# A rounding step moved from VectorE to ScalarE, and products of four groups in one GpSimd operation

**Trace summary.** How to read it: one execution, slowest core, us unless ns; L and a number is a source line. 1 busy time by engine, 2 the same in 40 slices (tenths; PEclk the granted TensorE clock), 3 DMA queues, 4 the chain that set the end, 5 groups by cost and what they waited for, 6 DMA issues and landing times.

```text
span 324.6 us, 3995 instructions
## 1 busy us (share of the span) xinstructions
PE 256.1 (79%) x1158; PEld 126.7 (39%) x1158; DVE 298.3 (92%) x329; ACT 244.4 (75%) x527; POOL 261.1 (80%) x147
## 2 busy tenths in 40 slices
PE   2675987658963997978897979879793959887994
PEld 1122322114421434524453434434441436335793
DVE  3869997999999999999999999999999799998973
ACT  2468878766886689698979987988888496657574
POOL 0076777479639999899999999999999988996771
PEclk9959997988997799999999999999999799999899
DMA  2690571920083002820083207410561000100003
GB/s 40 149 213 30 125 170 28 207 56 0 18 195 81 2 1 53 186 60 26 2 178 81 65 3 161 98 32 2 123 137 32 3 0 0 32 4 0 0 11 87
DMA packets 19261, 21.85 MB, mean 67 GB/s; under 512 B 6112, under 2 KB 15144, under 8 KB 19240
## 3 DMA queue, kind: packets, MB, share of 16 engines
q1 hardware_dynamic: 18520, 21.05, 28.6%
q10 hardware_dynamic: 720, 0.56, 0.9%
HBM read 2.72 MB, written 2.10 MB: 15 GB/s over the span
## 4 chain that ended last, share of the span: by engine, by line
POOL 38%; DVE 20%; issue 16%; PE 12%; ACT 8%; SPq 4%; DMA 2%; DVEq 0%; POOLq 0%; ACTq 0%
POOL product L905 18%; DVE states L1186 7%; DVE db L1166 7%; POOL qh_norm L952 5%; POOL qh_magic L932 4%; POOL qh_norm L927 3%; SPq L514 3%; ACT ps_decay L574 2%; DVE dt_rep L1186 2%; POOL qx_norm L938 2%; POOL qx_magic L932 1%; POOL qx_norm L927 1%; POOL dtx L913 1%; PE ps_f L1578 1%; POOL xq L946 1%
## 5 line engine op out<-in xcount | busy, mean ns | idle before, releaser
L905 POOL TENSOR_TENSOR product<-states,c_rep 128x1024 f32<-128x1024 f32 x59 | 128.1, 2187 | 18.6 <-DVE states L1186 18.1
L574 ACT ACTIVATE ps_decay<-dt_rep,aneg 128x512 f32<-128x512 f32 x128 | 86.9, 691 | 25.9 <-DVE states L1186 20.2
L1186 DVE TENSOR_TENSOR_SCAN states<-ps_decay,db 128x512 f32<-128x512 f32 x64 | 74.9, 1201 | 0.3
L1166 DVE SCALAR_TENSOR_TENSOR db<-ps_b,bbc_rep,dt_rep 128x2048 f32<-128x2048 f32 x31 | 72.0, 2324 | 0.8 <-PE ps_b L1530 0.8
L1186 DVE TENSOR_TENSOR_SCAN states<-ps_decay,states,db 128x512 f32<-128x512 f32 x54 | 66.6, 1260 | 1.8 <-ACT ps_decay L574 1.8
L1524 PE MATMUL ps_prep<-u_feat,wbc_rep 128*128 128x512 f32 x56 | 32.8, 669 | 11.4 <-ACT c_rep L650 11.3
L1530 PE MATMUL ps_b<-u_feat,wbc_rep 128*128 128x512 f32 x64 | 35.8, 642 | 5.4 <-DVE db L1166 5.2
L564 ACT ACT_TABLE_LOAD x26 | 33.4, 1283 | 0.5
L1488 PE MATMUL ps_y<-product,gather 128*32 128x512 f32 x248 | 33.5, 634 | 0.0
L1572 PE MATMUL ps_f<-gate_t,xq_t 128*128 128x352 f32 x48 | 18.4, 509 | 8.2 <-ACT hidden L657 7.0
L650 ACT ACTIVATE c_rep<-ps_prep,bbc_rep 128x512 f32<-128x512 f32 x28 | 19.2, 686 | 5.3 <-PE ps_prep L1524 5.1
(11 more groups left out here) (256 smaller groups left out, 495.5 us busy)
## 6 DMA issues: line engine op xcount, KB each, us to landing
dt_rep<-dtx SPq DMA_DIRECT2D x124, 128.0 KB, 2.4
x_tok<-in_L_attn_x SPq DMA_DIRECT2D x8, 256.0 KB, 3.0
out<-y_out SPq DMA_DIRECT2D x7, 256.0 KB, 2.3
dt_rep<-dtx ACTq DMA_DIRECT2D x4, 128.0 KB, 3.7
out<-y_out SPq DMA_DIRECT2D x2, 128.0 KB, 1.8
hidden<-in_L_ffn_w_down SPq DMA_DIRECT2D x1, 176.0 KB, 3.5
x_feat<-in_L_attn_x SPq DMA_DIRECT2D x8, 0.5 KB, 2.2
hidden<-in_L_ffn_w_gate SPq DMA_DIRECT2D x1, 128.0 KB, 2.8
```

The costliest lines, as they stand in the source:

```text
L574: nc.scalar.activation(ps_decay[BANK_OF[i]][:], dt_rep[p][:, c, 0, :], ACT.Exp, scale=aneg[:, c, m:m + 1]).then_inc(decay_done, 1)
L905: nc.gpsimd.tensor_tensor(in_turn(product[:, j % PRODUCTS]), in_turn(groups(s, 2 * j, 2)), in_turn(over(c_rep[p][:, j // SET_PAIRS, :], 2) ...
L1166: nc.vector.scalar_tensor_tensor(out=db[m % DB][:], in0=over(ps_b[:], QUADS), scalar=bbc_rep[:, 0, m:m + 1], in1=dt_rep[p][:, :, 1, :], op ...
L1186: nc.vector.tensor_tensor_scan(out=groups(s, k, 1)[:, 0, :], data0=ps_decay[BANK_OF[s.at(GROUPS, k)]][:], data1=db[k // QUADS % DB][:, k % ...
```

**Timings so far.**

- median of 3 runs: 326.41 us
- the profiled execution: 326.38 us, span 324.6 us
- VectorE busy: 298.3 us (92%)
- GpSimd busy: 261.1 us (80%)
- TensorE busy: 256.1 us (79%)
- ScalarE busy: 244.4 us (75%)
- GpSimd's products with C: 59 operations, 2,187 ns each

**Reference program.**

```python
def ssm(x, A, Bc, Cc, dt):                  # per batch, along the length
    h = exp(A * dt) * h_before + Bc * x * dt
    y = sum_over_n(Cc * h)                  # C times the states, summed over the 16 states

def fp4_quant_dequant(x):                   # last dimension, blocks of 16
    scale = max(max(abs(xb)) / 6.0, 1e-12)
    idx = searchsorted([0.25, 0.75, 1.25, 1.75, 2.5, 3.5, 5.0], abs(xb / scale))
    return [0.0, 0.5, 1.0, 1.5, 2.0, 3.0, 4.0, 6.0][idx] * sign(xb) * scale

h = silu(fp4_linear(x, w_gate)) * fp4_linear(x, w_up)
out = layernorm(x + fp4_linear(h, w_down))
```

**Change tried.** The rounding constants of the hidden block are no longer finished by VectorE. The Square on ScalarE has another scale, and a second ScalarE operation, a Copy with a bias in slot 11, adds a constant and writes the bfloat16 tile; the minimum is left out. VectorE's operation of slot 8 goes. This holds for the hidden blocks of the main loop; the last two units' hidden blocks, in the tail, are done as before, and so is x.

In units 2, 4 and 6, GpSimd multiplies the four groups of a set in one operation, in slots 3, 7, 11 and 15, where before it multiplied two groups in each odd slot.

```diff
+STEP_SCALE, STEP_LOW = (2.0 ** 23 / 12.0) ** 0.5, 2.0 ** 24 / 3.0
...
-    "act variance": 10, "act y": 11, "act x square": 7, "act h square": 7, "dve db": (15, 3, 7, 11), "pool dtx": 1,
+    "act variance": 10, "act y": 11, "act x square": 7, "act h square": 7, "act h step": 11, "dve db": (15, 3, 7, 11), "pool dtx": 1,
...
-    "dve h quant": {0: (1, False), 1: (4, False), 2: (5, True), 5: (8, False)}, "pool x norm": 3, "pool xq": 8,
+    "dve h quant": {0: (1, False), 1: (4, False), 2: (5, True)}, "pool x norm": 3, "pool xq": 8,
...
+def by_sets(s):
+
+    return s.first % 2 == 0 and s.beyond(1)
...
-                nc.scalar.activation(qh.magic[:], qh.norm[:], ACT.Square, scale=SQUARE_SCALE).then_inc(h_square_done, 1)
+                nc.scalar.activation(qh.magic[:], qh.norm[:], ACT.Square, scale=STEP_SCALE).then_inc(h_square_done, 1)
+
+            def step_of_h(g):
+
+                act.wait_ge(h_square_done, g.at(1, 1))
+                nc.scalar.activation(qh.magic[:], qh.magic[:], ACT.Copy, bias=STEP_LOW).then_inc(h_magic_done, 1)
...
                     if g is not None and k == AT["act h square"]:
                         square_h(g)
+                    if g is not None and k == AT["act h step"]:
+                        step_of_h(g)
...
             def times_c(s, j, p):
-                pool.wait_ge(scan_done, s.at(GROUPS, 2 * j + 2))
+                n = 2 if by_sets(s) else 1
+                pool.wait_ge(scan_done, s.at(GROUPS, 2 * (j + n)))
...
-                nc.gpsimd.tensor_tensor(in_turn(product[:, j % PRODUCTS]), in_turn(groups(s, 2 * j, 2)),
-                                        in_turn(over(c_rep[p][:, j // SET_PAIRS, :], 2)),
-                                        ALU.mult).then_inc(product_done, 1)
+                to = product[:, j % PRODUCTS:j % PRODUCTS + n].rearrange("p j g t -> p (j g) t")
+                nc.gpsimd.tensor_tensor(in_turn(to), in_turn(groups(s, 2 * j, 2 * n)),
+                                        in_turn(over(c_rep[p][:, j // SET_PAIRS, :], 2 * n)),
+                                        ALU.mult).then_inc(product_done, n)
...
-                    if s is not None and k % 2 and (a is not None or k < GROUPS - QUADS):
+                    if by_sets(s) and k % QUADS == QUADS - 1:
+                        times_c(s, k // 2 - 1, p)
+                    elif not by_sets(s) and k % 2 and (a is not None or k < GROUPS - QUADS):
                         times_c(s, k // 2, p)
...
-                    elif n == 5:
-                        dve.wait_ge(h_square_done, g.at(1, 1))
...
-                    last = quant_op(9 if n == 5 else n, flat(hidden[:]), None, qh, TILES * INNER, HIDDEN_SCALE)
+                    last = quant_op(n, flat(hidden[:]), None, qh, TILES * INNER, HIDDEN_SCALE)
```

More of the change, by code:

```diff
@@ L1230, in quant @@
                         dve.wait_ge(hq_done, g.at(1))
-                    last = quant_op(9 if n == 5 else n, flat(hidden[:]), None, qh, TILES * INNER, HIDDEN_SCALE)
+                    last = quant_op(n, flat(hidden[:]), None, qh, TILES * INNER, HIDDEN_SCALE)
                     if n == 2:
                         last.then_inc(h_inv_done, 1)
-                    elif n == 5:
-                        last.then_inc(h_magic_done, 1)
                         assert order_q.n == DVE_QUANT, order_q.n
```

**Estimate beforehand.** The prediction took a closed loop of ScalarE, VectorE's hidden tiles and GpSimd's normalisations to set the pace: 326.4 + 2.2 - 0.9 + 0.6 = 328.3, shaded to 327.6 us, range 324.9 to 329.4.

**Outcome.** Run time went up by 0.55%.

The changed kernel took 328.12 us, the median of 15 executions (325.83 to 330.75); the kernel before, timed beside it, took 326.36 us (325.84 to 327.32). The ratio is 1.0055, with a 95% interval of 1.0037 to 1.0073: slower by half a per cent. The spread has grown as well: a range of 1.5 us has become one of 4.9 us. Three executions, more than 1.5% above the fastest of their kernel (330.75, 330.98 and 336.11 us), stand in medians and ranges here, but neither in the ratios nor in the counts by clock.

A forecast was written before the change was run, and what follows sets the result against it.

The forecast's parts named there:

- VectorE is relieved, and keeps nothing of it: In six loop steps VectorE loses a 0.72 us operation, 0.63 us each in issue time, 3.8 us in all, without keeping it.
- Four full steps cost 0.5 to 0.8 us each, 2.2 us in all: In four loop steps with a full ScalarE, the Copy delays the window, hidden tiles and VectorE's work: plus 2.2 us.
- The window was to start 0.8 us later: ScalarE's SiLU window: the Copy takes 1.38 us, waits before the window absorb 0.59, so it starts about 0.8 us later.
- The first and the last step give back 0.9 us: First step, with no output for ScalarE to normalise, and last, with no window, give back 0.3 to 0.6 us each.
- The merged products start too late and cost 0.2 us in three units: GpSimd, even units: the first merged product waits for scans until near 161.95, delaying x's normalisation 0.2 us; 0.6 in all.
- The strongest way to the other side: ScalarE hides the Copy and VectorE keeps 0.63 us in five or six steps: about 323.2 us; any faster outcome had 0.25.

**Why the prediction was right, and where it missed.**

The prediction said 327.6 us where 328.12 were measured, slower, and named as the reason that ScalarE has no room for the new operation, so that VectorE's relief of 0.63 us a step is lost. That reason holds. The main cause of the measured outcome is the Copy in ScalarE's full stretch between the Square and its window: the changed kernel without it took 325.8 us in the median and 323.2 us in its best executions, where the changed kernel's best at the same granted clock took 325.8 us. Against the 326.4 us of the kernel before, the rest of the change so gave 3.2 us in its best executions, and the Copy took back 2.6; at granted clocks of 0.943 to 0.95 it cost about 3 us (328.65 to 329.37 us with it, 324.89 to 326.79 without). What was left in the best executions was a gain of 0.6 us and no loss. The changed kernel's longer times go with a lower TensorE clock, which the prediction did not have: at a mean clock of 0.968 or more it took 325.75 to 326.06 us, at 0.95 or less 328.65 us and more. So the reason for keeping nothing of the relief was sound, and the nearness of 327.6 to 328.12 is in good part luck.

**VectorE is relieved, and keeps nothing of it: right.** 0.63 us per step were to be freed, and they were. The wait before the hidden tiles grew from 0.45 to 0.96 to 1.15 us in the three middle steps, so 0.5 to 0.7 us of the relief were spent there at once.

**Four full steps cost 0.5 to 0.8 us each, 2.2 us in all: mis-sized.** At the full clock three steps became 0.01, 0.41 and 0.17 us longer, and the fourth, which has a fall of the clock before and after the change, 0.15 us shorter: 0.4 us in all. With the Copy and GpSimd's products in pairs the three were 0.02, 0.39 and 0.17 us longer, so this is the Copy's doing. The failing step is the size of ScalarE's free time, put at 0.17 + 0.42 = 0.59 us from the waits that the rows of one unit name. The window was to start 0.8 us later, counted from the Square; it started 0.39 us later (12.96 us against 12.57) in that unit, and 0.03 us later in the next. A Copy that takes 1.26 us to the start of the next operation so met 0.87 and 1.23 us of room. There are two reasons. The prediction took one unit for all four, and in the units on either side of it the same two waits are 0.34 to 0.35 and 0.48 us, 0.83 in all. And a wait that closes gives back more than itself, as short gaps close with it and operations without a gap overlap: two decays in a row take 1.29 us where one takes 0.69.

**The first and the last step give back 0.9 us: 0.7 us in one execution, 0.3 in another.** In the execution of 325.83 us the first step with a hidden block to quantize was 0.32 us shorter and the last 0.42, in the one of 330.33 us 0.28 and 0.01. Part of the first may be the clock's, which stood at 0.66 in 10 us of that step before the change and at 0.83 after it; how much, no run shows. The changed kernel's execution of 325.83 us was another 0.64 us ahead before that step began, with the clock at 1.00 from 40 to 60 us where it had been 0.91.

**The merged products start too late and cost 0.2 us in three units: nothing of it at the full clock, and the larger part not seen.** The product started at 161.16, took 3.88 us and let the normalisation of x begin at 165.00, 0.1 us behind the reciprocal that it needs; with products in pairs the steps were the same to 0.02 us. What was not seen is that the two halves of the change depend on one another. With the merged products alone the kernel took 333.57 us, 7.2 more than before, since VectorE's bfloat16 operation of 0.72 us ended only 0.38 us behind GpSimd's longer one (3.37 us). With the Copy in place that operation is gone, and merging does no such harm: with the Copy and products in pairs the kernel took 326.75 us, in the same set in which the changed kernel took 326.64.

**The clock was not in the sum at all.** The sum lands near the median with a term of 2.2 us that measured 0.4; the rest goes with TensorE's clock. The time of the kernel before follows its clock little: 326.07 to 326.93 us at a mean clock of 0.953, 325.25 to 326.61 us at 0.963 to 0.968, with some executions up to 327.53 us between the two and the only one lower, at 0.948, at 328.13 us. The changed kernel took 325.8 us at 0.973, 326.4 to 327.3 us at 0.96 to 0.963 and 328.65 us and more at 0.95 or less, a clock that 7 of its 23 executions had. Such clocks come with the merged products: 0.952 or less was seen in 8 of 10 executions without the Copy and in 3 of 4 with the merged products alone, but in none of 9 with the Copy and products in pairs, and in 1 of 48 of the kernel before. With them TensorE's pause before the transposes of the rounded hidden block was 1.88 us at one place, and there it was 0.80 us with the Copy and products in pairs and 0.86 us before the change. In the trace of an execution of 330.33 us the clock fell behind this pause (0.61 in the 4 us from 128 us on), and the matmuls that ran at the half level held up ScalarE, the Copy, and what stands behind it. So the pause before the gate matmuls, 0.29 us before the change and 1.36 us in the execution of 325.83 us, became 1.99 us; the clock then stood at 0.57 for 4 us, the half level of 1.2 GHz for most of it, and that step took 36.73 us instead of 34.29. The Trainium skill (TensorE: Matmul & The Clock Gate, What's actually happening) says that idle time puts TensorE's clock at half and activity at full rate again. The trace agrees as to the order, pause first and fall after, but the execution of 325.83 us had the same pause of 1.88 us and no fall, so a pause of this length only makes a fall possible.

**The strongest way to the other side**, that ScalarE hides the Copy, was put at 323.2 us. It did not come true. It named the right amount for a kernel without the Copy, whose two best executions took 323.2 us; that it fits to the tenth is luck, as the median of that kernel was 325.8 us.

What stays open is how the half per cent divides between the Copy and the clock. The two sets of the changed kernel gave 1.0055 and 1.0021; six executions of the first had a clock of 0.95 or less and one of the second, so much of that distance is the clock's. But extra matmuls in two of TensorE's pauses took 0.4% off the kernel before (ratio 0.996) and 0.2 to 0.6% off the changed one (0.9998, from 1.0055 and 1.0021). The slowest executions were gone and the difference between the two stayed; an explanation by these pauses alone has fallen.

**What to carry to other kernels.**

When work is taken from the busiest engine and given to one that is 75% busy, look at the stretch it goes to and not at the average: here ScalarE ran 12.6 us with hardly a gap just where the new operation went, and its start and end were tied, through GpSimd and TensorE, to the engine that was to be relieved. The room in such a stretch is read from each unit and not from one: the waits that the rows name were 0.59 us in one unit and 0.83 us in the next, and they were about two thirds of what the new operation found (0.87 and 1.23 us). A change of two parts should be tried with each part alone, in both directions, and an execution's mean clock belongs beside its time, since the fastest of 15 executions here was 2.3 us below the median.

**What the runs showed of the hardware.**

A VectorE tensor_scalar in bfloat16 of 128x1408, SBUF to SBUF, took 0.56 to 0.72 us where a GpSimd product of 2.2 us was near its end, and 3.35 to 3.37 us where one of 3.88 us had begun 0.9 us before; in the cases looked at it ended 0.38 to 0.39 us behind the product. One of 128x528 that read a padded tile took 0.40 us in the middle of a product of 3.88 us. VectorE's scans, which read one operand from PSUM, kept their 1.2 us next to the same products.

One GpSimd product of 128x2048 took 3.88 us, two of 128x1024 took 4.28 us. The first pair after the hidden block's normalisation had taken 4.57 us, its second product 2.45 instead of 2.16; the pair took 4.28 us once VectorE's operation beside it was gone.

With the same pause of TensorE of 1.88 us, the granted clock fell behind it in one execution of the changed kernel (0.61 over 4 us) and stayed at full in another.
